# Edge candidates: eight per block of 64 and the eight largest of the rest, one histogram of 264 candidates, destination columns built in layer two

## What was changed

A block gives 8 candidates instead of 16. After all blocks have struck theirs out, one maximum over all 2048 keys of the partition takes the 8 largest that are left, so there are 264 candidates instead of 512. The histogram is one piece: 48 one-hot instructions on VectorE, 16 on ScalarE and 66 products on TensorE instead of 96, 32 and 128, with the second one-hot array in another buffer. The products of the second chunk, which stood between the projection of h and the first expert, are gone. The 16 destination columns are built in layer two and the norm after it, where the bins of the second chunk were; sources are turned after that norm, before the wait for the projection.

```diff
@@ -31,11 +31,10 @@
 NODE_BITS = 10
 LAST = M - 1
 KEY0 = M * M
-BLOCK, PER_BLOCK = 64, 16
+BLOCK, PER_BLOCK = 64, 8
 NBL = EC // BLOCK
-CC = NBL * PER_BLOCK
-HCH = 256
-NCH = CC // HCH
+LATE = 8
+CC = NBL * PER_BLOCK + LATE
 STEPS = 16
 BINS = 32
 ROUNDS = 2
@@ -167,8 +166,8 @@
 
         def onehot_hist():
 
-            n = BINS * HCH // 2
-            return [CTw[:, k * n:(k + 1) * n].bitcast(BF16).rearrange("p (g q) -> p g q", q=4 * BINS) for k in range(2)]
+            n = BINS * CC // 2
+            return [z.bitcast(BF16).rearrange("p (g q) -> p g q", q=4 * BINS) for z in (CTw[:, 0:n], part(SLOTS * M // 2, n))]
 
         def same_dst(k, s):
 
@@ -547,13 +546,12 @@
 
             lo_hot, hi_hot = onehot_hist()
 
-            def histogram(pe, mm, c):
-
-                pe.wait_ge(S("hist_onehot"), c + 1)
-                pe.wait_ge(S("hist_steps"), c + 1)
-                for g in range(HCH // 4):
-                    last = mm(ps[:, 5, 0:P], hi_hot[:, g], lo_hot[:, g], start=c == 0 and g == 0,
-                              stop=c == NCH - 1 and g == HCH // 4 - 1, skip_group_check=True)
+            def histogram(pe, mm):
+
+                pe.wait_ge(S("hist_onehot"), 1)
+                pe.wait_ge(S("hist_steps"), 1)
+                for g in range(CC // 4):
+                    last = mm(ps[:, 5, 0:P], hi_hot[:, g], lo_hot[:, g], start=g == 0, stop=g == CC // 4 - 1, skip_group_check=True)
                 last.then_inc(S("hist_mm"), 1)
 
             def edge_rows(pe, mm, n):
@@ -659,7 +657,7 @@
             last.then_inc(S("seq_psum"), 1)
             edge_rows(pe, mm, 6)
             edge_rows(pe, mm, 7)
-            histogram(pe, mm, 0)
+            histogram(pe, mm)
             pe.wait_ge(S("ymix"), 1)
             for b in range(B):
                 last = mm(ps[0:PIX, b, 256:256 + C], ymix[INNER * b:INNER * (b + 1), :],
@@ -705,7 +703,6 @@
             for i in range(T):
                 last = mm(ps[:, 2, i * GD:(i + 1) * GD], nrmT[0:C, i * P:(i + 1) * P], W("w_gat"), start=True, stop=True)
             last.then_inc(S("h_psum"), 1)
-            histogram(pe, mm, 1)
             expert_hidden(pe, mm, 0)
 
             pe.wait_ge(S("h_split"), 1)
@@ -925,15 +922,13 @@
         def _(act):
             fn = nc.scalar.activation
 
-            def hi_steps(act, c):
+            def hi_steps(act):
 
                 act.wait_ge(S("digits"), 1)
-                if c >= 1:
-                    act.wait_ge(S("hist_mm"), c)
                 hi_hot = onehot_hist()[1]
                 for k in range(STEPS):
                     v = BINS - STEPS + k
-                    last = fn(hi_hot[:, :, 4 * v:4 * v + 4], hi16[:, c * HCH:(c + 1) * HCH].rearrange("p (g q) -> p g q", q=4),
+                    last = fn(hi_hot[:, :, 4 * v:4 * v + 4], hi16[:, :].rearrange("p (g q) -> p g q", q=4),
                               ACT.Sign, bias=W("steps")[:, k:k + 1])
                 last.then_inc(S("hist_steps"), 1)
 
@@ -978,7 +973,7 @@
             for n in range(4):
                 edge_row_out(act, n)
             act.wait_ge(S("wa_in"), 16)
-            hi_steps(act, 0)
+            hi_steps(act)
             act.wait_ge(S("w_in_psum"), 1)
             fn(gex, ps[:, 3, 0:PIX], ACT.Exp, scale=-1.0).then_inc(S("l1_exps"), 1)
             act.wait_ge(S("conv"), 1)
@@ -996,7 +991,6 @@
             act.wait_ge(S("z_psum"), 1)
             nc.scalar.copy(Z, ps[0:PIX, 0:B, 256:256 + C]).then_inc(S("z_sb"), 1)
 
-            hi_steps(act, 1)
             act.wait_ge(S("nrmT_psum"), 1)
             nc.scalar.copy(nrmT[0:C, :], bank2(0, C)).then_inc(S("nrmT_sb"), 1)
             ranks_wide(act, 0, SLOTS // 2)
@@ -1088,16 +1082,13 @@
             V = nc.vector
             link = chain(dve, "dve_chain")
 
-            def histogram_bins(c):
+            def histogram_bins():
 
                 lo_hot, hi_hot = onehot_hist()
                 dve.wait_ge(S("digits"), 1)
-                if c >= 1:
-                    dve.wait_ge(S("hist_mm"), c)
                 for hot, of, n in ((hi_hot, hi16, BINS - STEPS), (lo_hot, lo16, BINS)):
                     for v in range(n):
-                        last = V.tensor_scalar(hot[:, :, 4 * v:4 * v + 4],
-                                               of[:, c * HCH:(c + 1) * HCH].rearrange("p (g q) -> p g q", q=4),
+                        last = V.tensor_scalar(hot[:, :, 4 * v:4 * v + 4], of[:, :].rearrange("p (g q) -> p g q", q=4),
                                                float(v), None, ALU.is_equal)
                         if of is lo16 and v == BINS - 1:
                             last.then_inc(S("hist_onehot"), 1)
@@ -1128,6 +1119,7 @@
                     yield
 
             def destinations():
+                dve.wait_ge(S("hist_mm"), 1)
                 for s in range(SLOTS):
                     last = V.tensor_scalar(dst_hot()[:, s, :], iota_h[:, :], dstf[:, s:s + 1], None, ALU.is_equal)
                     if s == SLOTS - 1:
@@ -1135,18 +1127,16 @@
                     yield
 
             def edge_work():
-                yield from histogram_bins(0)
+                yield from histogram_bins()
                 yield from same_destinations()
-                yield from histogram_bins(1)
+                yield from destinations()
                 yield from sources_turned()
-                yield from destinations()
             work_left = edge_work()
             done = [0]
             HIST0 = 2 * BINS - STEPS
             SAME = HIST0 + 2 * SLOTS - 1
-            HIST1 = SAME + 2 * BINS - STEPS
-            TURNED = HIST1 + T
-            HOT = TURNED + SLOTS
+            HOT = SAME + SLOTS
+            TURNED = HOT + T
 
             def edges_to(n):
 
@@ -1293,7 +1283,7 @@
                 link(V.tensor_tensor(centred[:, :, :], tok[:, :, :], mv[:, 0:2 * T:2].unsqueeze(2).to_broadcast([P, T, C]),
                                      ALU.subtract))
                 if n <= 3:
-                    edges(8)
+                    edges(4 if n == 2 else 3)
                 if n == 6:
                     weights_lo(2)
                 dve.wait_ge(S("rstd"), n)
@@ -1310,13 +1300,13 @@
                 layer_norm(2)
                 dve.wait_ge(S("wb_in"), 16)
                 link(V.tensor_tensor(Wm, W("w_attn"), W("triu"), ALU.mult))
-                edges(4)
+                edges(3)
                 dve.wait_ge(S("gram_psum"), 1)
                 V.tensor_copy(Gm, ps[0:C, 2, 0:B * C]).then_inc(S("products_sb"), 1)
                 slot_ranks()
                 dve.wait_ge(S("p_psum"), 1)
                 V.tensor_copy(Pm, ps[0:C, 3, 0:B * C]).then_inc(S("products_sb"), 1)
-                edges(8)
+                edges(6)
                 dve.wait_ge(S("l2_out"), 1)
                 tv = tok[:, :, :].rearrange("p i c -> p (i c)")
                 V.tensor_tensor(tv, bank(4), tv, ALU.add).then_inc(S("t2"), 1)
@@ -1335,20 +1325,18 @@
 
             def edge_blocks(step):
 
+                if step == 2:
+                    link(V.max(comp[:, CC - LATE:], key[:, 0:EC]))
+                    return
                 for b in range(NBL):
                     piece = key[:, b * BLOCK:(b + 1) * BLOCK]
-                    first, second = (comp[:, b * PER_BLOCK + 8 * r:b * PER_BLOCK + 8 * r + 8] for r in range(2))
-                    if step == 0:
-                        last = V.max(first, piece)
-                    elif step == 1:
-                        last = V.match_replace(piece, first, piece, -1.0)
-                    else:
-                        last = V.max(second, piece)
+                    most = comp[:, b * PER_BLOCK:(b + 1) * PER_BLOCK]
+                    last = V.max(most, piece) if step == 0 else V.match_replace(piece, most, piece, -1.0)
                 link(last)
 
             def kept_numbers():
 
-                link(V.tensor_reduce(rest, comp[:, PER_BLOCK - 1::PER_BLOCK], AX.X, ALU.max))
+                link(V.tensor_copy(rest, comp[:, CC - 1:]))
                 link(V.tensor_scalar(comp, comp, 0.0, None, ALU.max))
                 link(V.tensor_scalar(compi, comp, -1.0, float(KEY0), ALU.mult, ALU.add))
                 link(V.tensor_scalar(srcc, compi, M - 1, None, ALU.bitwise_and))
@@ -1400,10 +1388,7 @@
                 with dve.If(more > 0):
 
                     V.tensor_copy(key[:, EC:], keptall)
-                    for b in range(NBL):
-                        piece = key[:, b * BLOCK:(b + 1) * BLOCK]
-                        last = V.match_replace(piece, comp[:, b * PER_BLOCK + 8:(b + 1) * PER_BLOCK], piece, -1.0)
-                    last.then_inc(S("groups_steps"), 1)
+                    V.match_replace(key[:, 0:EC], comp[:, CC - LATE:], key[:, 0:EC], -1.0).then_inc(S("groups_steps"), 1)
                     dve.wait_ge(S("groups_steps"), 1)
                     V.tensor_scalar(key[:, :], key[:, :], 0.0, None, ALU.max).then_inc(S("groups_steps"), 1)
                     dve.wait_ge(S("groups_steps"), 2)
@@ -1479,7 +1464,8 @@
 
```

(11 more changed lines are left out.)

## What the kernel has to compute

```python
h = (x_flat @ W_gat).reshape(M, HEADS, NUM_EXPERTS)          # M = 1024
src = jnp.concatenate([edge_index[0], loops])
dst = jnp.concatenate([edge_index[1], loops])
a_src = (h * att_src).sum(-1)
a_dst = (h * att_dst).sum(-1)
e = jax.nn.leaky_relu(a_src[src] + a_dst[dst], negative_slope=0.2)
e_max = jax.ops.segment_max(e, dst, num_segments=M)
ee = jnp.exp(e - e_max[dst])
denom = jax.ops.segment_sum(ee, dst, num_segments=M)
alpha = ee / (denom[dst] + 1e-16)
msg = h[src] * alpha[:, :, None]
agg = jax.ops.segment_sum(msg, dst, num_segments=M).reshape(M, HEADS * NUM_EXPERTS) + b_gat
```

## Where the time went without the edit

| what | value |
|---|---|
| median of 3 runs | 299.44 us (298.87 to 303.97) |
| the profiled execution | 299.15 us, span 297.0 us |
| busy: PE (TensorE), DVE (VectorE), ACT (ScalarE), POOL (GpSimd) | 221.8, 213.6, 103.7, 60.7 us |
| chain that ended last, by engine | DVE 37%, PE 32%, POOL 16%, issue 7% |
| granted TensorE clock, whole span | 0.832 |
| granted clock 106.4 to 112.65, 112.65 to 118.5, 126.7 to 140.3 us | 0.57, 1.00, 0.79 |
| key search, first maximum to digits (DVE) | 18.1 to 51.4 us |
| layer two and the norm before the graph layer | 81.3 to 99.7 us |
| graph layer, h projected to first scatter product | 106.4 to 126.7 us |

### Profiler output for the unedited kernel

How to read it: one execution, slowest core, us unless ns; L and a number is a source line. 1 busy time by engine, 2 the same in 40 slices (tenths; PEclk the granted TensorE clock), 3 DMA queues, 4 the chain that set the end, 5 groups by cost and what they waited for, 6 DMA issues and landing times.

```text
span 297.0 us, 5097 instructions
## 1 busy us (share of the span) xinstructions
PE 221.8 (75%) x1923; PEld 165.4 (56%) x1923; DVE 213.6 (72%) x716; ACT 103.7 (35%) x187; POOL 60.7 (20%) x58
## 2 busy tenths in 40 slices
PE   3960375367976499699999615877859899999983
PEld 0740345366974398245567402666628478888850
DVE  1399989899977964932984694467694877887862
ACT  1221113822804332500002102208625367667650
POOL 5000000100020200000000206000120058878780
PEclk9999999679557559959995558775985999999999
DMA  6600000100000000000000017000000000000001
GB/s 242 255 0 1 0 0 3 55 0 2 2 2 0 2 0 3 0 1 2 0 0 4 4 29 327 0 4 4 3 0 2 0 0 0 2 2 0 0 0 35
DMA packets 1724, 7.35 MB, mean 25 GB/s; under 512 B 160, under 2 KB 800, under 8 KB 1312
## 3 DMA queue, kind: packets, MB, share of 16 engines
q1 hardware_dynamic: 1696, 6.98, 6.5%
HBM read 6.72 MB, written 0.26 MB: 24 GB/s over the span
## 4 chain that ended last, share of the span: by engine, by line
DVE 37%; PE 32%; POOL 16%; issue 7%; ACT 4%; DMA 1%; POOLq 1%; SPq 0%; DVEq 0%
POOL FHr L497 13%; PE ps L593 5%; POOL small L462 4%; DVE CT L1099 2%; PE ps L555 2%; DVE key L1344 2%; PE ps L536 2%; PE ps L792 2%; DVE big L1132 2%; DVE small L1287 2%; PE ps L887 1%; DVE shared L1342 1%; DVE shared L1346 1%; DMA X<-x 1%; PE ps L683 1%
## 5 line engine op out<-in xcount | busy, mean ns | idle before, releaser
L497 POOL TENSOR_TENSOR FHr<-big,FHr 128x512 fp32r<-128x512 f32 x32 | 41.4, 1296 | 29.8 <-ACT FHr L1065 29.8
L462 POOL TENSOR_TENSOR small<-small,halfneg 128x8 f32<-128x8 f32 (+1 forms) x6 | 10.8, 1796 | 165.7 <-DVE small L1597 59.1
L887 PE MATMUL ps<-N4r,FW12r 128*128 128x512 f32 x128 | 35.8, 404 | 0.2 <-DVE N4r L1656 0.2
L1750 DVE TENSOR_TENSOR big<-ps,big 128x512 f32<-128x512 f32 x32 | 22.0, 691 | 9.7 <-ACT big L1071 9.6
L887 PEld LDWEIGHTS ps<-N4r,FW12r 128*128 128x128 f32 x128 | 24.9, 195 | 6.3 <-DVE N4r L1656 0.7
L593 PE MATMUL ps<-big 128*128 128x392 bf16 x128 | 24.1, 356 | 2.8 <-DVE big L1132 2.8
L1071 ACT ACTIVATE big<-ps 128x512 f32<-128x512 f32 x32 | 19.2, 600 | 15.6 <-PE ps L887 15.6
L1745 DVE TENSOR_TENSOR big<-ps,big 128x512 f32<-128x512 f32 x32 | 21.7, 682 | 0.7 <-PE ps L913 0.7
L544 PE MATMUL ps<-FHr,FW3r 128*128 128x512 f32 x64 | 20.0, 394 | 1.9 <-POOL FHr L497 1.9
L593 PEld LDWEIGHTS ps<-big 128*128 128x128 bf16 x128 | 13.3, 105 | 14.0 <-DVE big L1132 3.6
L536 PE MATMUL ps<-zeros_h 128*128 128x512 bf16 x49 | 13.9, 438 | 8.4 <-DVE tok L1624 8.4
(11 more groups left out here) (321 smaller groups left out, 446.4 us busy)
## 6 DMA issues: line engine op xcount, KB each, us to landing
shared<-edges SPq DMA_DIRECT2D x2, 1024.0 KB, 6.4
CT<-wd SPq DMA_DIRECT2D x1, 2048.0 KB, 7.5
WB<-wb SPq DMA_DIRECT2D x1, 634.0 KB, 9.3
WA<-wa SPq DMA_DIRECT2D x1, 547.5 KB, 8.2
big<-wd SPq DMA_DIRECT2D x1, 512.0 KB, 8.4
shared<-wc SPq DMA_DIRECT2D x1, 400.0 KB, 3.1
X<-x SPq DMA_DIRECT2D x1, 256.0 KB, 4.0
out<-x SPq DMA_DIRECT2D x1, 256.0 KB, 3.2
```

The costliest lines, as they stand in the source:

```text
L462: nc.gpsimd.tensor_tensor(rstd[0:rows, 0:cols], vareps[0:rows, 0:cols], halfneg[0:rows, 0:cols], ALU.pow).then_inc(S("rstd"), 1)
L497: return nc.gpsimd.tensor_tensor(lo, full, hi.bitcast(F32), ALU.subtract)
L887: last = mm(bank(3 * (n % 2) + k), FW12[:, l, c:c + HID], tokens_r()[:, h * HALF:(h + 1) * HALF], start=l == 0, stop=l == 1)
L1750: V.tensor_tensor(fungated(n), bank(3 * (n % 2) + 1), fsil(n), ALU.mult).then_inc(S("fhid_u"), 1)
```

## Timing with the edit

Run time went down by 4.4%.

The changed kernel takes 286.86 us (median of 10 runs, 283.11 to 289.81), the kernel before 299.38 us beside it: ratio 0.9558, interval 0.951 to 0.9607, about 12.5 us less. In the profiled execution (289.63 us, span 287.8 us, granted clock 0.814) TensorE ran the products of layer two at the half clock, as it did not in the profile of before, which lengthened that layer by 1.9 us there. A second profile of the changed kernel shows it too, a variant with the same instructions up to that point does not; whether the change brings it about is open.

The account below looks back on a forecast made before the run. Two stretches were taken to be on the path to the end: VectorE's key search and the graph layer up to and through the scatter. 299.4 - 4.3 - 5.8 - 2.0 + 0.5 = 287.8 us, range 284.0 to 292.0 us.

Parts of the forecast that it names:

- The front: Key search on VectorE, almost without idle time: one maximum over 2048 columns and 264-column passes gain 4.3 us, carried on.
- The graph layer: Histogram products and destination columns gone from before the scatter: it starts 14.5 us after the projections, not 20.4; 5.8 us gained.
- The scatter's clock: Scatter on TensorE: with no idle time before it, it may keep its clock; about 2 us more gained.
- Layer two overfilled: Waits of layer two: six columns (2.45 us) where 2.15 us fit, and four in another; 0.5 us lost.
- The other side: Graph layer: gather no earlier, four scatter groups at 5.45 us each, costing 8.2 us, about 304 us; slower given 0.02.

## Afterwards

### Why the prediction was right

The forecast was 287.8 us in a range of 284 to 292; 286.86 us were measured against 299.38 us before. The main cause lies in two stretches of the path. VectorE's key search, with hardly any idle time, became 4.35 us shorter (29.05 instead of 33.40 us), and the graph layer starts its scatter 5.6 us sooner after the projection and at the full clock, because neither the histogram's products (TensorE) nor the destination columns (VectorE) stand before it. With the new key search kept and both parts of the graph layer undone the kernel took 294.48 us: about 5 us of the gain come from the front (the search and the single histogram, ahead of layer two), and from the graph layer 7.6 us against the 286.86 us, or 6.2 us against the 288.31 us that the changed kernel took when it was measured again beside it. That the total came within 1 us of the forecast is in part luck: single executions of the changed kernel took 283 to 290 us, and the layer two and scatter terms were both off, as told below.

- *The front: 4.3 us.* Measured 4.35 us for the key search itself, and 4.74 us at the tokens of layer two, 0.2 us of it from before the search. One maximum over 2048 columns took 2.29 us where 2.3 was worked out from the 0.69 us of a 512-column one, and a 264-column one 0.44 us where 0.43 was. That these gains reach the end was read from VectorE having almost no idle time there. The kernel with both parts of the graph layer undone confirms it: its scatter starts 5.2 us earlier than before.

- *The graph layer: scatter 14.5 us after the projection instead of 20.4.* Measured 14.9 us. The step that mattered was to price the first expert and the gather at the low clock, about 8 us, and not at the 5.4 us that the rows of before show: they took 3.76 and 5.25 us. The removed histogram had been the one to run while the clock was low (0.56 granted over it, 1.00 after it). With 64 products put back in its place the kernel lost 2.9 us, not their 5.95 us, since the two that follow were 3.6 us faster.

- *Both parts count.* With the columns alone put back to the end of the graph layer the kernel took 290.33 us, with the products alone 289.73 us, with both 294.48 us, against 286.86 us. At the scatter's start the two costs add up, 2.7 and 2.3 us alone and 5.3 us together, since the first keeps VectorE busy after the gather and the second puts off the end of the gather itself, by 2.3 us. Neither alone is the gain.

- *The scatter's clock: 2 us.* This term took the scatter to keep its clock when no idle time precedes it. It does, but the size was off on both sides. The first four groups took 10.83 instead of 13.55 us, 2.7 us. But the full clock then ended sooner, and the sixteen output products of the second expert took 3.68 us where they took 2.60 us with the columns put back. There the scatter started at nearly the same time (118.73 against 118.50 us) and ended 1.9 us later, yet the last expert output was copied at the same time. Timeline of ScalarE, that kernel, then the changed one (line 1009 the copy, 1011 the gates' exponential):

```profile
159.62 0.59 ACT L1009 COPY CT<-ps 128x512 f32<-128x512 f32 x1 [5.02 <-PE ps L528]
161.18 0.21 ACT L1011 ACTIVATE gtmp<-gtmp 128x8 f32<-128x8 f32 x1 [0.97 <-DVE gtmp L1589]
```

```profile
159.58 0.59 ACT L1009 COPY CT<-ps 128x512 f32<-128x512 f32 x1 [5.02 <-PE ps L528]
160.06 0.21 ACT L1011 ACTIVATE gtmp<-gtmp 128x8 f32<-128x8 f32 x1
```

With the columns back, the exponential waits 0.97 us for VectorE after the copy. In the changed kernel it follows the copy at once, so the expert outputs (TensorE, granted clock 0.58 from 139.9 to 160.2 us) ended last and took back 1 us of the scatter's gain. The exponential follows the copy at once also with only the histogram products put back and with the columns in the idle time after the projections; in a second profile of the changed kernel VectorE ended last again, by 1.62 us. So this loss is there in some executions only, and the runs do not settle when.

- *Layer two overfilled: 0.5 us lost.* This was the cost of more columns in the waits than there was idle time. From the start of GpSimd's power instruction in the norm ahead of that layer to the residual sum at its end it took 10.02 us in the kernel before, with the histogram's bins in the waits, and 9.94 us with columns in them (the kernel with only the histogram products put back); three kernels with neither took 9.74 to 9.88 us. So the columns cost nothing against the bins and at most 0.2 us against empty waits, about what they add to GpSimd's power instruction (told below), as long as TensorE's sixteen products ran at the full clock (1.97 us). In both profiles of the changed kernel these ran at the half clock, 3.67 us, and the same stretch took 12.13 us. Two of the three profiles with columns there show this and none of the five without, so that the columns favour it is neither shown nor excluded. With the columns moved out of layer two into 6 us of idle time after the projections the time was 287.79 us, no better.

- *The other side, about 304 us if the clock spoiled the scatter.* Nothing of it came: the scatter ran at 2.4 GHz from its first product in every profile in which it followed the expert products without idle time. The Trainium skill, Advanced Engine Details and Errata, section Clock Domains, says that the array's clock is gated to 1.2 GHz when idle; the trace agrees at the scatter, whose first group had 0.50 to 0.64 granted after 2.76 us of idle time (four profiles) and 1.00 without.

### What to carry to other kernels

Price what follows a removed piece of TensorE work at the clock that the removed piece had, read from the granted clock of its stretch: the piece may have paid for bringing the clock up, and its removal then gives back less than its own time. Work on one engine that another engine waits for can go into any earlier idle time, and need not go to a special place: the sixteen columns left the scatter's start free in both places tried. A maximum of eight costs mostly by its columns (0.44, 0.69 and 2.29 us for 264, 512 and 2048), so one over all 2048 columns could replace 32 small ones of 64 columns, which took 4.14 us together.

### What the runs showed of the hardware beyond that

Halving the histogram chunk after the projection made the gather end later than with the whole chunk (12.6 against 11.4 us after the projection's end), as then the chunk, the first expert and the gather all ran at the low clock (0.50 to 0.51 granted), where with the whole chunk the clock rose during the chunk (0.58 over it) and the two that follow had 1.00: less work took longer. Both kernels have the new key search; which property of the work lets the clock rise is not shown.

GpSimd's power of 128x8 ahead of layer two, 2.02 to 2.03 us in the five profiles with no destination columns beside it, took 2.27 us in all three profiles with four columns of 128x1024 on VectorE meanwhile. Timeline of the changed kernel, GpSimd and the four columns on VectorE, and of GpSimd in the kernel with the columns in the idle time:

```profile
79.41 2.27 POOL L461 TENSOR_TENSOR small<-small,halfneg 128x8 f32<-128x8 f32 x1 [28.97 <-DVE small L1282]
79.96 1.67 DVE L1124 TENSOR_SCALAR big<-iota_h,small 128x1024 bf16<-128x1024 f16 x4
```

```profile
79.27 2.02 POOL L461 TENSOR_TENSOR small<-small,halfneg 128x8 f32<-128x8 f32 x1 [28.96 <-DVE small L1282]
```

The Trainium skill, GPSIMD Engine Reference, section Key points, says that GpSimd shares its SBUF interfaces with VectorE, with contention when a VectorE instruction is in a two-port mode or has two SBUF inputs; the trace agrees in that the power took 0.25 us longer beside the four columns, and no run here shows which of the two it was. In all three profiles the power ended 0.04 to 0.05 us after the last of the four columns. Three columns beside the next such power, which ended 0.18 us before it, left it at 2.01 us. So the rows fit a power that is held up only where the columns outlast it; no run tests this.
